# A graph network on one core: shorter normalisation factors, a reordered TensorE step, more slots for the last pass

### What does this kernel compute?

```python
def _layernorm(x, axis=-1, eps=1e-05):
    m = jnp.mean(x, axis=axis, keepdims=True)
    v = jnp.var(x, axis=axis, keepdims=True)
    return (x - m) / jnp.sqrt(v + eps)

h = jnp.maximum(_layernorm(x), 0.0)
x = x + _L0_gnn_ref(h, ...)   # two GATv2 layers (8 heads, 2 heads), then a two-layer MLP with layer_norm and gelu
h = jnp.maximum(_layernorm(x), 0.0)
x = x + _L1_gnn_ref(h, ...)   # attention over the sources
h = jnp.maximum(_layernorm(x), 0.0)
x = x + _L2_gnn_ref(h, ...)   # messages by relation
h = jnp.maximum(_layernorm(x), 0.0)
x = x + _L3_gnn_ref(h, ...)   # GATv2 (4 heads), batch norm, gelu

# one GATv2 layer
z = leaky_relu(xl[src] + xr[dst] + edge_attr @ We, 0.2)
score = einsum('ehc,hc->eh', z, att)
a = exp(score - segment_max(score, dst)[dst])
out = segment_sum(xl[src] * (a / denom[dst])[..., None], dst)
```

### What was edited?

The sequence of `norm_factors` gets a new form: a bit-level first guess of the root, then one polynomial of fourth degree in factored form in place of three Newton steps. The passes a, m, l, f, g and n call it. In the second attention layer (`wide`), TensorE takes the scores of chunk t - 2 first, then the projections of chunk t - 1, then the transposes of chunk t, then the older results; ScalarE's copies move by one step along with them. The target pass has eight slots instead of four. The batch norm, which runs once, forms its first guess in one instruction less.

```diff
--- before.py
+++ after.py
@@ -636,8 +636,11 @@
 
 
 
-LN_OPS = 15
-RSQRT_SEED = float(0x5F3759DF)
+LN_OPS = 9
+
+ROOT_SEED = float(0x5F300000 + (1 << 23))
+ROOT_SCALE = 1.10606751939365 / 4.0
+ROOT_A, ROOT_B = (-0.9322618031379118, 1.8184306153336605), (-4.37773760592639, 5.608073367639728)
 
 
 def row_moments(nc, x, bn):
@@ -651,23 +654,25 @@
 
 
 
+
     v = nc.vector
     me, ve, mo, vo = (bn[:, :, i] for i in (1, 2, 4, 5))
-    mean2, t1, t2, var, y = (sm[:, i, :] for i in range(5))
+    mean2, b1, b2, b3, y, bias = (sm[:, i, :] for i in range(6))
     v.tensor_tensor(mean2, me, mo, ALU.add)
-    v.tensor_tensor(t2, ve, vo, ALU.add)
-    ch(v.tensor_tensor(t1, me, mo, ALU.subtract))
-    ch(v.tensor_tensor(var, t1, t1, ALU.mult))
-
-    ch(v.scalar_tensor_tensor(t1, var, 16.0, t2, ALU.mult, ALU.add))
-    ch(v.tensor_scalar(var, t1, 1.0 / D, EPS, ALU.mult, ALU.add))
-    ch(v.tensor_scalar(t1.bitcast(I32), var.bitcast(I32), 1, None, ALU.logical_shift_right))
-    ch(v.tensor_scalar(y.bitcast(I32), t1.bitcast(I32), -1.0, RSQRT_SEED, ALU.mult, ALU.add))
-    for _ in range(3):
-        ch(v.tensor_tensor(t1, y, y, ALU.mult))
-        ch(v.scalar_tensor_tensor(t2, t1, -0.5, var, ALU.mult, ALU.mult))
-        ch(v.scalar_tensor_tensor(y, t2, 1.5, y, ALU.add, ALU.mult))
-    v.scalar_tensor_tensor(sm[:, 5, :], mean2, -0.5, y, ALU.mult, ALU.mult).then_inc(ready, 1)
+    v.scalar_tensor_tensor(b2, ve, D * EPS, vo, ALU.add, ALU.add)
+    ch(v.tensor_tensor(b1, me, mo, ALU.subtract))
+    ch(v.tensor_tensor(b3, b1, b1, ALU.mult))
+
+    ch(v.scalar_tensor_tensor(b1, b3, 16.0, b2, ALU.mult, ALU.add))
+    ch(v.tensor_scalar(b3.bitcast(I32), b1.bitcast(I32), -0.5, ROOT_SEED, ALU.mult, ALU.add))
+    ch(v.tensor_tensor(b2, b3, b3, ALU.mult))
+
+    ch(v.scalar_tensor_tensor(b1, b2, ROOT_SCALE, b1, ALU.mult, ALU.mult))
+    v.scalar_tensor_tensor(b2, b1, ROOT_A[0], b1, ALU.add, ALU.mult)
+    ch(v.scalar_tensor_tensor(y, b1, ROOT_B[0], b1, ALU.add, ALU.mult))
+    ch(v.scalar_tensor_tensor(b3, b2, ROOT_A[1], b3, ALU.add, ALU.mult))
+    ch(v.scalar_tensor_tensor(y, y, ROOT_B[1], b3, ALU.add, ALU.mult))
+    v.scalar_tensor_tensor(bias, mean2, -0.5, y, ALU.mult, ALU.mult).then_inc(ready, 1)
 
 
 
@@ -982,7 +987,7 @@
                     return
                 act.dma_start(rows(T[{"a": "H1", "b": "HR"}[tag]], n), oE[k][:, :, :]).then_inc(s_st[k], 16)
             if wide:
-                stages = [(L, features), (L - 1, turned), (L, exponents), (L + 2, results)]
+                stages = [(L - 1, features), (L - 2, turned), (L, exponents), (L + 2, results)]
             else:
                 stages = [(L, values), (L, features), (L - 1, normed), (L - 1, turned), (L, exponents), (L + 2, results)]
             flow(act, stages, slots=SL, looped=tag != "a")
@@ -1065,7 +1070,10 @@
                     last = mm(bB[:, :], oE[k][:, j, :, :].rearrange("p s r -> p (s r)"), em[k][:, j:j + 1],
                               start=isinstance(n, int) and n == 0 and j == 0, stop=isinstance(n, int) and n == NCH - 1 and j == J - 1)
                 last.then_inc(S["bs"], 1)
-            stages = [(L, project), (L, scores), (L - 1, turn), (L + 1, results)]
+            if wide:
+                stages = [(L, scores), (L - 1, project), (L - 2, turn), (L + 1, results)]
+            else:
+                stages = [(L, project), (L, scores), (L - 1, turn), (L + 1, results)]
             if tag == "g":
                 stages.append((L + 3, moments))
             flow(pe, stages, slots=SL)
@@ -1966,8 +1974,7 @@
             ch(v.tensor_scalar(ex2, ps[:, D:2 * D], 1.0 / N, EPS, ALU.mult, ALU.add))
             ch(v.tensor_tensor(t1, mean, mean, ALU.mult))
             ch(v.tensor_tensor(var, ex2, t1, ALU.subtract))
-            ch(v.tensor_scalar(t1.bitcast(I32), var.bitcast(I32), 1, None, ALU.logical_shift_right))
-            ch(v.tensor_scalar(y.bitcast(I32), t1.bitcast(I32), -1.0, RSQRT_SEED, ALU.mult, ALU.add))
+            ch(v.tensor_scalar(y.bitcast(I32), var.bitcast(I32), -0.5, ROOT_SEED - float(1 << 23), ALU.mult, ALU.add))
             for _ in range(4):
                 ch(v.tensor_tensor(t1, y, y, ALU.mult))
                 ch(v.scalar_tensor_tensor(t2, t1, -0.5, var, ALU.mult, ALU.mult))
@@ -2091,7 +2098,7 @@
 
     with ExitStack() as ctx:
         m = Mem(nc, ctx, "o")
-        SL = 4
+        SL = 8
         four = range(SL)
         ix = [m.sb(f"ix{k}", [P, J], I32) for k in four]
         ag, h, x3, t1, t2, t3, gl, y = ([m.sb(f"{n}{k}", [P, J, D]) for k in four] for n in
```

### What did one profiled run look like?

How to read it: one execution, slowest core, us unless ns; L and a number is a source line. 1 busy time by engine, 2 the same in 40 slices (tenths; PEclk the granted TensorE clock), 3 DMA queues, 4 the chain that set the end, 5 groups by cost and what they waited for, 6 DMA issues and landing times. The chain is left out here.

```text
span 8242.2 us, 90936 instructions
## 1 busy us (share of the span) xinstructions
PE 4426.0 (54%) x13024; PEld 2465.7 (30%) x13024; DVE 6269.4 (76%) x19979; ACT 2833.6 (34%) x6940; POOL 4556.9 (55%) x4361
## 2 busy tenths in 40 slices
PE   0004666664666666774005898778767777710000
PEld 0002222222333335663003456633323343310000
DVE  4407999996777777887788997788779999978532
ACT  0003444442222224554451000144435545457300
POOL 2777666664777765554771000165547666623577
PEclk9997666666777775555557995588865555555555
DMA  5003433444333331113982004586645555523232
GB/s 167 3 1 70 85 83 83 85 84 68 79 81 80 81 75 33 38 38 65 122 128 27 4 1 126 141 129 133 127 96 103 101 102 101 103 99 127 81 95 88
DMA packets 910225, 687.26 MB, mean 83 GB/s; under 512 B 599695, under 2 KB 748972, under 8 KB 909450
## 3 DMA queue, kind: packets, MB, share of 16 engines
q1 hardware_dynamic: 515806, 377.81, 17.3%
q0 software_dynamic: 137984, 138.92, 15.3%
q10 hardware_dynamic: 256232, 168.62, 6.5%
HBM read 491.06 MB, written 227.24 MB: 87 GB/s over the span
## 5 line engine op out<-in xcount | busy, mean ns | idle before, releaser
L1779 POOL DMA_INDIRECT f_dg<-t_D,c_at x392 | 376.3, 960 | 1222.2 <-POOLq L179 952.1
L794 POOL DMA_INDIRECT a_xg<-t_XL,c_at x784 | 823.6, 1051 | 404.2 <-issue 228.2
L794 POOL DMA_INDIRECT b_xg<-t_H,c_at x784 | 847.9, 1081 | 349.8 <-issue 236.7
L794 POOL DMA_INDIRECT g_xg<-t_D,c_at x784 | 790.8, 1009 | 440.0 <-issue 209.8
L1127 POOL DMA_INDIRECT t_RANK<-m_place,m_at x392 | 384.9, 982 | 343.0 <-DMA m_place<-t_POS 242.8
L440 POOL DMA_INDIRECT t_XL<-su_pos,su_scatx x392 | 389.2, 993 | 243.9 <-DMA t_XL<-in_nodes 124.8
L1312 POOL DMA_INDIRECT l_d<-t_D,l_ix x392 | 394.9, 1007 | 185.6 <-issue 118.3
L2147 POOL DMA_INDIRECT out<-o_y,o_ix x392 | 390.1, 995 | 159.2 <-issue 153.1
L930 ACT ACTIVATE a_hn<-a_xg,a_sm 128x64 f32<-128x64 f32 x784 | 270.2, 427 | 502.4 <-DVE a_sm L670 501.9
L1049 PE MATMUL a_bank<-a_zt,c_att1r 128*128 128x512 f32 x196 | 199.7, 1122 | 336.2 <-DVE a_zt L839 336.2
L1361 ACT ACTIVATE l_hn<-l_xs,l_sm 128x64 f32<-128x64 f32 x784 | 265.0, 426 | 279.8 <-DVE l_sm L670 192.7
(11 more groups left out here) (440 smaller groups left out, 14485.9 us busy)
## 6 DMA issues: line engine op xcount, KB each, us to landing
a_start<-t_START SPq DMA_DIRECT2D x98, 256.0 KB, 4.1
t_XSD<-a_xg SPq DMA_DIRECT2D x98, 256.0 KB, 4.2
t_H<-a_oE ACTq DMA_DIRECT2D x98, 256.0 KB
b_start<-t_START SPq DMA_DIRECT2D x98, 256.0 KB
l_xb<-t_XSD SPq DMA_DIRECT2D x49, 512.0 KB
f_rl<-t_REL SPq DMA_DIRECT2D x49, 512.0 KB
g_xb<-t_XSD SPq DMA_DIRECT2D x98, 256.0 KB
g_start<-t_START SPq DMA_DIRECT2D x98, 256.0 KB, 3.8
```

The source lines that it names most:

```text
L794: nc.gpsimd.indirect_dma_start(xg[k][:, j, i, :], None, table, bass.IndirectOffsetOnAxis(ap=C["at"][:, i, n * J + j:n * J + j + 1], axis=0 ...
L1779: nc.gpsimd.indirect_dma_start(dg[k][:, u, j, :], None, T["D2"], bass.IndirectOffsetOnAxis(ap=C["at"][:, 0, (2 * n + u) * J + j:(2 * n + u ...
```

### What were the times without the change?

| | |
|---|---|
| median of 3 runs | 8242.13 us (8237.93 to 8242.85) |
| the profiled execution | 8244.47 us, span 8242.2 us |
| PE busy | 4426.0 us (54%) |
| DVE busy | 6269.4 us (76%) |
| ACT busy | 2833.6 us (34%) |
| POOL busy | 4556.9 us (55%) |
| mean granted TensorE clock | 0.656 of full speed |

### What did the forecast say?

Bounds were taken pass by pass: VectorE in first and third attention, with gathers close behind, a ring in nodes, gathers in logits and second layer. Gains summed to 335 us, so 7907, stated as 7900 us; range 7810 to 8000 us.

### Did it help?

Faster: a run takes 3.7% less time than it did.

The changed kernel took 7932.46 us (median of 8 runs, 7925.25 to 7943.84) against 8238.72 us before (8 runs, 8229.75 to 8244.73): a ratio of 0.963, 95% interval 0.962 to 0.9641. The profiled executions have spans of 8242.2 us before and 7928.0 us after, 314.2 us apart.

What follows compares the result with a forecast made beforehand.

Steps and rivals of the forecast that it cites:

- target pass: Last pass: scatters, 543 us altogether, were put at about the pass's length; eight slots would give perhaps 3 us.
- second layer: Second attention layer: the reorder removes most of VectorE's 258.5 us idle, but gathers bind the pass; 25 us allowed.
- The price of the sequence: Normalisation factors on VectorE: 5 x 0.167 + 6 x 0.034 = 1.04 us saved a chunk.
- whatever its width: VectorE: one small instruction was claimed to cost 167 ns at any width.
- first attention pass: VectorE 94% busy, so 98 chunks would give 102 us; with GpSimd's gathers close behind, 90 us taken.
- node pass: VectorE's factors and ScalarE wait for each other, a ring through one buffer; 40 steps give 42 us.
- MLP pass: The pass was put at 65 us of gain from the shorter factors.
- relation pass: The pass was put at 25 us of gain from the shorter factors.
- third attention pass: VectorE 92% busy, gathers 10.5 us against about 11.9 us a chunk; 80 us taken.
- The feared way to a slower kernel: Second layer: TensorE, waiting for a just-landed gather, delays VectorE 2 us a chunk; other passes gain nothing; near 8440 us; slower 0.03.
- the 0.39 us of issue a scatter: Target pass: issue taken as 153.1/392 = 0.39 us on top of 995 ns a scatter, 543 us altogether.
- the sum of 335 us: Whole kernel: gains of 90 + 80 + 42 + 65 + 25 + 5 + 25 + 3 us, giving 7907 us.

### Why was the prediction right, and where three terms of it were not?

The time was forecast at 7900 us, from a sum of 7907, and came out at 7932, within the range. The main cause is the shorter sequence of normalisation factors: with it alone the kernel took 7998.2 us where the kernel before took 8277.3 on the same chip, 279 us less. Some 50 of these 279 us are no time of the sequence itself but waits for instructions in one loop, which the forecast had no term for. The whole change is worth 306 us between the medians of the result. The new order of the second layer brings about 36 us, the eight slots 2.9 us.

The price of the sequence was right. A small VectorE instruction was put at 167 ns and a chained step, which waits for the one before it, at 34 ns of idle time; after the change they cost 166 and 34 ns, so five instructions and six steps fewer are 1.04 us a chunk. The forecast's "whatever its width" was not right: on 16 elements a partition such an instruction takes 175 ns, on 20 it takes 179. The Trainium skill, VectorE: DVE Perf Modes, section The TRN2 errata — SBUF-src ops pay a fixed extra latency per instruction, gives (N + 151)/0.96 ns for an fp32 addition of two tensors of N elements a partition, checked there at 512 and 2048. For N = 8 that is an estimate of 166 ns, and the trace agrees (165 to 167 ns). Where VectorE binds or stands in the binding ring, the price turned into time: 87 us in the first attention pass (forecast 90) and 47 us in the node pass (forecast 42). In the first attention pass the forecast took 12 us off the full 102 us because GpSimd's gathers stand close behind; what grew is VectorE's wait for ScalarE's copy of TensorE's projections, from 3.1 to 31.9 us, so the right size there came in part by luck.

The MLP pass was put at 65 us without a row behind it, and gave 5.6. The failed step is that VectorE's time was taken for the pass's time there. TensorE bound it, at the lower of its clock levels (granted clock 0.50): in a step of 7.1 us it waited 0.68 and 0.79 us for two copies by ScalarE of transposes that it had just made and needed at once. What VectorE saved became VectorE's own wait for TensorE's product, 34.7 us before and 151.0 us after. With another stage of TensorE put between each of those transposes and its product, the pass fell from 711.7 to 588.9 us.

The relation pass was put at 25 us and gave 84. The failed step is the size: the forecast took the shorter sequence for all that could change, and discounted it. The sequence itself is worth about 36 us, more than forecast: the pass took 692.7 us with the long sequence and without the waits told next, 656.8 us with the short one. The other 50 us are waits in VectorE's loop that the profile puts down to nothing, 56.0 us before and 4.9 after, nearly all of them once a turn of the loop: fetches of its instructions. 64 clears put once ahead of this loop, with the long factors in place, made the kernel before 50 us faster (8277.3 to 8227.2) and took 39 of 173 packets from the instruction queue, all of them in the stretch of this loop (47 to 8). The change removed these waits by accident: by the code, the loop of four steps lost 20 operations and 24 waits for a semaphore, and the code ahead of it became shorter as well. Which of the two did it was not tried.

The third attention pass was put at 80 us and gave 51. The forecast held gathers on GpSimd to be what stands next; leaving half of them out changed the pass by 4 us (1162.9 to 1159.0). VectorE's wait for the copy of TensorE's projections rose from 4.4 to 62.9 us in its place, which is more than the missing half of the 102 us that VectorE saved. That this ring of TensorE, ScalarE and VectorE binds is read from the wait and was not tried by itself.

In the second layer, 25 us were forecast and 35 came, but the reason was half wrong. The forecast said that the pass was bound by its gathers, since GpSimd was occupied 194 of 200 us. The gathers were not the bound yet: in the old order the pass takes 1190 us with half of the gathers, as with all. The ring of TensorE's projections, ScalarE's copy and VectorE bound it, and gathers stood about 36 us behind; with half of them left out, the new order takes 960 us. The feared way to a slower kernel, TensorE held up by a gather that has just landed, did not come: VectorE's wait for the projections fell from 258.5 to 37.4 us.

In the target pass 3 us were forecast and 2.9 came, but the 0.39 us of issue a scatter was misread: 40.0 of the 153.1 us lie ahead of the first scatter. The following ones stand 0.30 us apart, so 392 of them at 0.995 + 0.30 us take 508 us, as long as from the first to the last in the trace of before (7724.2 to 8232.5 us), and not 543.

So the sum of 335 us against the 314 us between the traces is right in good part by luck: two errors of 59 us cancel (MLP and relations), and one of 29 us (third attention) is made up in part by the rest.

### What carries over to other kernels?

A shorter sequence on the busiest engine is worth its time only in passes where that engine ends the step; look in each pass for the wait that will grow (here VectorE's for TensorE in the MLP pass, 35 to 151 us) before pricing it. High occupation does not show a bound: GpSimd, occupied 97% of the time by its gathers, was not the bound, and leaving out half of them showed it in one run. Waits without a releaser that come back once per turn of a loop are worth a look at the instruction queue: move or shorten the loop.

### What did the runs show of the hardware that was not expected?

VectorE stood idle about 7 us in each turn of one loop, in two waits of 3.2 to 4.9 and 1.8 to 3.2 us, with four packets of the instruction queue in the 10 us around them. Putting 64 instructions ahead of the loop brought this to 0.47 us and the queue from 47 to 8 packets in that stretch. Which block borders the loop crossed, no trace shows.
